# The last expert's result in column halves at the end of a perceiver layer

## The chip, the cores and the metric

One Trainium2 chip, one of its cores. The metric is the device time of one execution in microseconds; the time before is 551.2 us, the median of three runs (550.33 to 552.48).

## What is computed

One layer in three steps, each added to the residual: a cross attention of 256 latent rows (512 wide) over 25088 context rows with one small projection, an attention block whose projections are attentions over learned tokens, and a mixture of eight experts of which each row uses two. Only the last step touches the change:

```python
scores = jnp.einsum('btd,ed->bte', x, gate_w)
topk_scores, topk_idx = jax.lax.top_k(scores, 2)
topk_probs = jax.nn.softmax(topk_scores, axis=-1)
total_probs = jnp.sum(one_hot(topk_idx, 8) * topk_probs[..., None], axis=-2)
h12 = jnp.einsum('btd,ehd->bteh', x, w12)
h1, h2 = (h12[..., :1024], h12[..., 1024:])
hidden = silu(h1) * h2
expert_out = jnp.einsum('bteh,edh->bted', hidden, w3)
y = jnp.sum(total_probs[..., None] * expert_out, axis=-2)
x = x + y
```

x has 256 rows of 512, all in float32.

## The kernel before

The code is written for each engine on its own, with semaphores between them, and each engine runs its instructions in the order in which they are written. TensorE (PE) multiplies, ScalarE (ACT) and VectorE (DVE) round and subtract, SyncE (SP) issues the loads and the two stores of the result.

Float32 products are made of three rounded ones. Each operand is split into a high part (rounded to fp32r, by ACT) and a low part (what the rounding left, by DVE), and the products high by high, high by low and low by high are summed in PSUM.

In the mixture, the rows that chose an expert (at most 128) are gathered by a product with a 0/1 matrix `sel`, and its result is added back by a product with the transposed matrix `selT`, the scatter. The two accumulator banks `acc_b` (bank 2 and bank 3, one for each 128 rows of x) hold the sum over all eight experts. A kernel branch for the case in which an expert has more than 128 rows isn't run here.

An expert's weights come in 12 units of 128 x 1024, each split into a high and a low part in a ring of four (`w_split[:, i % 4]`). Units 0 to 7 make the hidden values (L1053), units 8 to 11 the down product (L1086): each of the four holds two blocks of 128 hidden places by 512 output columns, and each block takes three matmuls of 512 columns, so 24 matmuls write `y_b`, which is bank 1. PE waits for `part_low` (DVE has written the low part of a unit) and `hidT_low` (hidden values turned and split), and raises `part_used` once for each unit; ACT splits unit i only when unit i - 4 is used.

After the down product of an expert, ACT writes `y_hi`, the result times its routing weight and rounded (L1487, it waits for `part_used`), DVE writes `y_lo` (L2026, waits for `y_high`), and PE scatters with four matmuls of 512 columns (L1030 and L1031: high and low part, for each of the two row tiles; it waits for `y_low`). For experts 0 to 6 the next expert's eight hidden units stand between the down product and the scatter. Behind the last expert nothing stands between: down product, `y_hi`, `y_lo`, scatter, and then DVE adds each accumulator bank to its row tile of `xres` (L2050), each addition releasing one store of 256 KB (L366). DVE waits before both additions for the last scatter as a whole (L2048).

Of the kernel before, what the change touches and what calls it, by code (L numbers as in the profile page):

```python
# [5 lines left out]
F32 = mybir.dt.float32  # L6
F32R = mybir.dt.float32r
ALU = mybir.AluOpType
# [9 lines left out]
def perceiver_layer(nc, x, ctxT, wi, Wo, bo, qKT, qV, kKT, kV, vKT, vV, pKT, pV, fKT, fV, w12T, w3T, gateT, out):  # L18
# [29 lines left out]
    with ExitStack() as ctx:  # L48
# [187 lines left out]
        def ev(name):  # L236
            if name not in events:
                events[name] = sem(name)
            return events[name]
# [243 lines left out]
        def _(pe):  # L483
# [531 lines left out]
            def turn_sel(e):  # L1015
# [7 lines left out]
                                         start=(st == 0), stop=(st == ST - 1))  # L1023
                last.then_inc(ev("sel_turned"), 2)

            def scatter(e, b, start=False, stop=False):

                pe.wait_ge(ev("y_low"), e + 1)
                for st in range(ST):
                    pe.matmul(acc_b[st], selT[:, b, st, :], y_hi, start=start, stop=False)  # L1030
                    last = pe.matmul(acc_b[st], selT[:, b, st, :], y_lo, start=False, stop=stop)  # L1031
                last.then_inc(ev("scattered"), 1)

            def sparse_expert(e, b, first=False, last_one=False):

                if not first:
                    pe.wait_ge(ev("xg_high"), e - b + 2)
                    pe.wait_ge(ev("xg_low"), e - b + 2)
                if b:

                    pe.wait_ge(ev("selT_out"), e + 1)
                    pe.wait_ge(ev("weights_ready"), e + 1)
                x_hi, x_lo = (xg[:, part, :, b * CAP:(b + 1) * CAP] for part in range(2))
                for i in range(2 * KC):
                    k, half = i // 2, i % 2
                    if first and i % KC == 0:
                        pe.wait_ge(ev("xg_high"), i // KC + 1)
                        pe.wait_ge(ev("xg_low"), i // KC + 1)
                    pe.wait_ge(part_low, 12 * e + i + 1)
                    w = w_split[:, i % 4]  # L1050
                    for n, (lhs, part) in enumerate(((x_hi, 0), (x_hi, 1), (x_lo, 0))):
                        for h in range(2):
                            last = pe.matmul(SB[2 * half + h], lhs[:, k, :], w[:, part, 512 * h:512 * (h + 1)],  # L1053
                                             start=(k == 0 and n == 0), stop=(k == KC - 1 and n == 2))
                    last.then_inc(part_used, 1)

                def turn_hidden(half):
                    pe.wait_ge(ev("hid_made"), 2 * e + half + 1)
                    if not (first and half == 0) and not (b == 0 and half):
                        pe.wait_ge(ev("hidT_low"), 2 * e + half)  # L1060
                    for c in range(4):
                        last = pe.transpose(hidden_bank(b, half)[:, c * P:(c + 1) * P], hid_rows[:, half, c * P:(c + 1) * P], ident[:])  # L1062
                    last.then_inc(ev("hid_turned"), 1)

                if not first:
                    scatter(e - 1, 1 - b, start=isinstance(e, int) and e == 1)
                turn_hidden(0)

                if b == 0:
                    if first:  # L1070
                        pe.wait_ge(ev("route_parts"), 1)
                    turn_sel(e)
                elif not last_one:
                    if isinstance(e, int) and e == 1:
                        pe.wait_ge(ev("sel_ready"), 2)
                    gather(e + 1)
                turn_hidden(1)
                for i in range(2 * KC, 12):
                    pe.wait_ge(part_low, 12 * e + i + 1)
                    if i % 2 == 0:  # L1080
                        pe.wait_ge(ev("hidT_low"), 2 * e + (i - 8) // 2 + 1)
                    w = w_split[:, i % 4].rearrange("p a (j n) -> p a j n", n=C)
                    for jj in range(2):
                        j = 2 * (i - 8) + jj
                        for n, (a, part) in enumerate(((0, 0), (0, 1), (1, 0))):
                            last = pe.matmul(y_b, hidT[:, a, j, :], w[:, part, jj, :], start=(j == 0 and n == 0),  # L1086
                                             stop=(j == HT - 1 and n == 2))
                    last.then_inc(part_used, 1)
# [3 lines left out]
            with pe.If(crowded < 1):  # L1092
                sparse_expert(0, 0, first=True)
                sparse_expert(1, 1)
                with pe.Fori(2, E - 3, 2) as e:
                    sparse_expert(e, 0)
                    sparse_expert(e + 1, 1)
                sparse_expert(E - 2, 0)
                sparse_expert(E - 1, 1, last_one=True)
                scatter(E - 1, 1, stop=True)  # L1100
            with pe.Else():
                turn_dense()
                dense_expert(0, 0)
# [7 lines left out]
        def _(act):  # L1111
# [339 lines left out]
            def sparse_expert(e, b, first=False, last_one=False):  # L1451
                def silu(half):
                    act.wait_ge(part_used, 12 * e + 7 + half)
                    act.activation(sil_g[:, half, :], SB[2 * half], ACT.Silu).then_inc(silu_ready, 1)

                def hidden_high(half):
                    act.wait_ge(ev("hid_turned"), 2 * e + half + 1)
                    act.activation(hidT[:, 0, 4 * half:4 * half + 4, :].rearrange("p j t -> p (j t)"), hidden_bank(b, half),
                                   ACT.Copy).then_inc(ev("hidT_high"), 1)

                if b == 0:

                    act.wait_ge(ev("sel_ready"), 1 if isinstance(e, int) and e == 0 else 2)
                    if not isinstance(e, int) or e:
                        act.wait_ge(ev("sel_turned"), e)
                    act.activation(sel_now, sel[:, :, bass.ds(e, 2), :].bitcast(F32), ACT.Copy).then_inc(ev("sel_staged"), 2)
                if first:
                    act.activation(warm, eps_col, ACT.Silu)
                for i in range(4, 10):
                    high(e, b, i)  # L1470
                silu(0)
                silu(1)
                hidden_high(0)
                high(e, b, 10)
                hidden_high(1)
                high(e, b, 11)
                if b == 0:
                    act.wait_ge(ev("sel_turned"), e + 2)
                    act.activation(selT.rearrange("p e s t -> p (e s t)"), SB[0], ACT.Copy).then_inc(ev("selT_out"), 2)
                elif not last_one:  # L1480
                    gathered_high(e + 1)
                if not last_one:
                    for i in range(4):
                        high(e + 1, 1 - b, i)
                act.wait_ge(part_used, 12 * e + 12)
                act.wait_ge(ev("weights_ready"), e - b + 2)
                act.activation(y_hi, y_b, ACT.Copy, scale=place_weight[:, b:b + 1]).then_inc(ev("y_high"), 1)  # L1487
# [21 lines left out]
        def _(dve):  # L1509
# [468 lines left out]
            def low(e, b, i):  # L1978
                low_part(e, b, i).then_inc(part_low, 1)
# [6 lines left out]
            def sparse_expert(e, b, first=False, last_one=False):  # L1986
# [33 lines left out]
                if not last_one:  # L2020
                    for i in range(4):
                        low(e + 1, 1 - b, i)
                dve.wait_ge(ev("y_high"), e + 1)
                if b == 0:
                    dve.wait_ge(ev("weights_ready"), e + 2)
# [4 lines left out]
            with dve.If(crowded < 1):  # L2030

                dve.memset(most, 0.0).then_inc(part_low, 1)
                low(0, 0, 1)
                gathered_first_low(0)
                low(0, 0, 2)
                gathered_first_low(1)
                low(0, 0, 3)
                sparse_expert(0, 0, first=True)
                for e in range(5, E):
                    last = select(e)  # L2040
                last.then_inc(ev("sel_ready"), 1)
                sparse_expert(1, 1)
                with dve.Fori(2, E - 3, 2) as e:
                    sparse_expert(e, 0)
                    sparse_expert(e + 1, 1)
                sparse_expert(E - 2, 0)
                sparse_expert(E - 1, 1, last_one=True)
                dve.wait_ge(ev("scattered"), E)  # L2048
                for st in range(ST):
                    dve.tensor_tensor(xres[:, st, :], xres[:, st, :], bank[2 + st], ALU.add).then_inc(  # L2050
                        ev("x_added"), ST * (E - 1) + 1 if st == 0 else 1)
            with dve.Else():
# [40 lines left out]
```

## Time and profile before

| | |
|---|---|
| time, median of three runs | 551.2 us (550.33 to 552.48) |
| time of the profiled execution | 552.37 us |
| its span, first to last instruction | 550.6 us |
| mean granted TensorE clock | 0.978 of full speed |
| PE busy | 509.6 us, 93% of the span |
| DVE busy | 419.7 us, 76% |
| ACT busy | 328.4 us, 60% |

All durations of the sections below come from the one profiled execution. It lies 1.77 us above its span, and 1.17 us above the median of the runs. Line numbers (L1086) are those of the kernel before.

### The profile page before, as it was taken

The page shows a single profiled execution, that of the slowest core. Times are in us where ns is not written, and L with a number is a line of the kernel's source. Part 1 is how long each engine was busy: PE and PEld are TensorE (multiplying, and loading weights), DVE is VectorE, ACT ScalarE, POOL GpSimd, SP SyncE. Part 2 cuts the span into 40 slices and gives each one's busy share as a digit, 9 for nine tenths or more (in the row PEclk, how much of TensorE's full clock was granted, in tenths as well). Part 3 has the DMA queues.
Part 4 walks back from the last instruction along what each step waited for, and adds up shares of the span by engine and source line. Part 5 has one row for each costly group of instructions (what it writes and reads, how often), then busy time and mean ns, then how long its engine had stood idle before and what let it go on. Part 6 is the DMA issues. An engine that isn't in the chain of part 4 may idle for free.

```text
span 550.6 us, 11108 instructions
## 1 busy us (share of the span) xinstructions
PE 509.6 (93%) x4215; PEld 345.9 (63%) x4215; DVE 419.7 (76%) x708; ACT 328.4 (60%) x639; POOL 34.7 (6%) x105
## 2 busy tenths in 40 slices
PE   5989999999999987689998989898799999999995
PEld 1434444444454444479866777687688888888873
DVE  2277778777877786958574876998898998998984
ACT  2445544554455445546574636876587788778772
POOL 2000001111110101000312000000000000000000
PEclk9999999999999997899999999998999999999998
DMA  8899898888987400506420302558867987986001
GB/s 332 325 347 397 303 340 323 325 320 334 377 339 265 164 1 2 202 29 230 154 78 1 141 13 80 227 197 331 311 233 280 389 318 250 364 323 210 0 2 40
DMA packets 35937, 122.45 MB, mean 222 GB/s; under 512 B 2609, under 2 KB 2609, under 8 KB 31282
## 3 DMA queue, kind: packets, MB, share of 16 engines
q1 hardware_dynamic: 35602, 121.27, 59.3%
q8 instruction: 34, 0.56, 0.4%
q10 hardware_dynamic: 288, 0.52, 0.3%
q14 instruction: 13, 0.11, 0.1%
HBM read 121.26 MB, written 0.52 MB: 221 GB/s over the span
## 4 chain that ended last, share of the span: by engine, by line
PE 45%; DVE 11%; ACT 4%; issue 2%; DVEq 0%; POOL 0%; ACTq 0%
PE score_banks L1053 15%; PE bank L1086 8%; PE score_banks L662 2%; PE score_banks L713 2%; DVE w_split L1832 2%; PE score_banks L862 2%; PE bank L672 1%; PE score_banks L886 1%; PE score_banks L1009 1%; PE bank L862 1%; PE bank L1062 1%; PE bank L662 1%; PE bank L536 1%; ACT w_split L1362 1%; ACT arena L1367 1%
## 5 line engine op out<-in xcount | busy, mean ns | idle before, releaser
L1132 ACT ACTIVATE xprobs<-score_banks,small 128x512 f32<-128x512 f32 (+1 forms) x104 | 67.9, 664 | 98.2 <-DVEq L1564 69.3
L1689 DVE TENSOR_TENSOR w_split<-arena,w_split 128x1024 fp32r<-128x1024 f32 x96 | 114.0, 1220 | 6.2 <-ACT w_split L1263 4.2
L1263 ACT ACTIVATE w_split<-arena 128x1024 fp32r<-128x1024 f32 x96 | 100.7, 1060 | 14.6 <-PE score_banks L1053 9.9
L490 PE MATMUL bank<-arena,wi_sb 128*64 128x512 f32 (+1 forms) x400 | 91.9, 600 | 6.4 <-DMA arena<-in_ctxT 6.4
L1053 PE MATMUL score_banks<-w_split,xg 128*128 128x512 f32 x384 | 88.9, 390 | 1.0 <-issue 1.0
L1573 DVE STREAM_TRANSPOSE xprobsT<-xprobs 128x1024 f32<-128x1024 f32 (+1 forms) x52 | 61.6, 1184 | 34.1 <-ACT xprobs L1132 32.7
L1053 PEld LDWEIGHTS score_banks<-w_split,xg 128*128 128x128 f32 x384 | 71.7, 188 | 16.9 <-ACT xg L1432 1.3
L1545 DVE TENSOR_REDUCE small<-score_banks 128x2 f32<-128x1024 f32 (+1 forms) x52 | 57.2, 1138 | 15.0 <-PE score_banks L521 15.0
L490 PEld LDWEIGHTS bank<-arena,wi_sb 128*64 128x64 f32 x400 | 26.6, 138 | 54.9 <-issue 53.6
L521 PE MATMUL score_banks<-k_full,hT 64*32 64x256 f32 (+1 forms) x1664 | 50.0, 372 | 5.3 <-ACT xprobs L1132 4.1
L536 PE MATMUL bank<-xprobsT,v_rows 128*64 128x256 f32 x392 | 48.5, 390 | 0.0
L1086 PE MATMUL bank<-w_split,hidT 128*128 128x512 f32 x192 | 46.6, 399 | 0.9 <-DVE hidT L1995 0.9
L536 PEld LDWEIGHTS bank<-xprobsT,v_rows 128*64 128x64 f32 x392 | 28.4, 140 | 24.3 <-issue 14.0
L521 PEld LDWEIGHTS score_banks<-k_full,hT 64*32 64x32 f32 x1664 | 27.8, 108 | 24.4 <-issue 12.9
L1086 PEld LDWEIGHTS bank<-w_split,hidT 128*128 128x128 f32 x192 | 36.1, 192 | 8.8 <-issue 1.5
L1832 DVE TENSOR_TENSOR w_split<-arena,w_split 128x1024 fp32r<-128x1024 f32 x16 | 19.1, 1220 | 4.6 <-ACT w_split L1362 4.2
L886 PE MATMUL score_banks<-w_split,fT_hi 128*128 128x512 f32 x64 | 20.2, 397 | 2.2 <-DVE fT_lo L1826 1.3
L1132 ACT ACTIVATION_READ_ACCUMULATOR xprobs<-score_banks,small 128x1 f32 x104 | 21.3, 205 | 0.0
L1362 ACT ACTIVATE w_split<-arena 128x1024 fp32r<-128x1024 f32 x16 | 16.6, 1065 | 1.6 <-PE score_banks L886 1.4
L1656 DVE TENSOR_TENSOR w_split<-arena,w_split 128x1024 fp32r<-128x1024 f32 x14 | 16.6, 1218 | 1.1 <-ACT w_split L1245 1.0
L1115 ACT ACTIVATE k_full<-bank 128x512 f32<-128x512 f32 (+1 forms) x25 | 14.8, 593 | 1.9 <-PE bank L490 1.9
L1245 ACT ACTIVATE w_split<-arena 128x1024 fp32r<-128x1024 f32 x16 | 16.0, 1050 | 0.0
(303 smaller groups left out, 724.8 us busy)
## 6 DMA issues: line engine op xcount, KB each, us to landing
arena<-in_ctxT SPq DMA_DIRECT2D x23, 2048.0 KB, 8.9
arena<-in_w12T SPq DMA_DIRECT2D x32, 1024.0 KB, 5.0
arena<-in_w3T SPq DMA_DIRECT2D x16, 1024.0 KB, 5.6
arena<-in_fKT SPq DMA_DIRECT2D x4, 1024.0 KB, 8.0
arena<-in_fV SPq DMA_DIRECT2D x4, 1024.0 KB, 5.3
arena<-in_ctxT SPq DMA_DIRECT2D x4, 512.0 KB, 6.1
arena<-in_Wo SPq DMA_DIRECT2D x1, 2048.0 KB
arena<-in_kKT SPq DMA_DIRECT2D x1, 1024.0 KB, 11.0
```

What stands on the lines that cost most here:

```text
L490: last = pe.matmul(kp_bank[b][DH * h:DH * (h + 1), 0:half], wi_sb[:, k, :], ctx_buf[:, b, k, h * half:(h + 1) * half], start=(k == 0), sto ...
L521: last = pe.matmul(score_banks[32 * i:32 * (i + 1), 2 * p + h, 256 * q:256 * q + blocks * group], q_scaled[rows, 32 * qb:32 * (qb + 1)], g ...
L536: last = pe.matmul(of_bank[DH * h:DH * (h + 1), 0:T], v_rows[par][:, part, j * P + DH * h:j * P + DH * (h + 1)], xprobsT[par][:, :, 32 * b ...
L886: last = pe.matmul(FB[0][st], probs_part[:, n, :], w_split[:, g % 4, part, (n % 2) * C:(n % 2 + 1) * C], start=(n == 0 and a == 0), stop=( ...
L1053: last = pe.matmul(SB[2 * half + h], lhs[:, k, :], w[:, part, 512 * h:512 * (h + 1)], start=(k == 0 and n == 0), stop=(k == KC - 1 and n = ...
L1086: last = pe.matmul(y_b, hidT[:, a, j, :], w[:, part, jj, :], start=(j == 0 and n == 0), stop=(j == HT - 1 and n == 2))
L1132: act.activation(xprobs[:, qb, 0:2 * width].rearrange("p (h n) -> p h n", h=2), score_banks[:, 2 * p:2 * p + 2, 256 * q:256 * q + width], ...
L1263: act.activation(w_split[:, i % 4, 0, :], raw, ACT.Copy).then_inc(part_high, 1)
L1545: dve.tensor_reduce(neg_chunk[:, 4 * st + 2 * p:4 * st + 2 * p + 2], banks[:, :, :, 0:width], AX.XY, ALU.max, negate=True).then_inc(max_st ...
L1573: dve.transpose(xprobsT[b][:, tiles, 0:width], xprobs[:, tiles, 0:width]).then_inc(probs_turned, 1)
L1689: return dve.tensor_tensor(w_split[:, i % 4, 1, :], raw, w_split[:, i % 4, 0, :].bitcast(F32), ALU.subtract)
L1832: dve.tensor_tensor(w_split[:, g % 4, 1, :], ffv_raw(g % (NFT // 2)), w_split[:, g % 4, 0, :].bitcast(F32), ALU.subtract).then_inc(ev("ffv ...
```

## The change

It touches only the last expert, and of it only what follows the hidden values. The down products of its units 8 to 11 are written in column halves: columns 0 to 255 go to bank 1, columns 256 to 511 to the second of the score banks, `SB[1]`, whose last reader in this expert is DVE's product that makes the hidden values. PE walks units 8 and 9 for the first half and then for the second, then units 10 and 11 in the same way. It no longer raises `part_used` after units 8 and 9; it raises it by two after units 10 and 11 of the first half and by two again after those of the second. ACT and DVE write `y_hi` and `y_lo` by halves, and PE scatters by halves, the first half for both row tiles, then the second. `scattered` is raised after each row tile of the second half, and DVE adds a row tile when that tile's count is reached.

```diff
+            y_half = [bank[1][:, 0:C // 2], SB[1][:, 0:C // 2]]
+            def down_in_halves(e):
+                for units, ends in (((8, 9), False), ((10, 11), True)):
+                    for c in range(2):
+                        for i in units:
+                            if c == 0:
+                                pe.wait_ge(part_low, 12 * e + i + 1)
+                                if i % 2 == 0:
+                                    pe.wait_ge(ev("hidT_low"), 2 * e + (i - 8) // 2 + 1)
+                            w = w_split[:, i % 4].rearrange("p a (j n) -> p a j n", n=C)
+                            for jj in range(2):
+                                j = 2 * (i - 8) + jj
+                                for n, (a, part) in enumerate(((0, 0), (0, 1), (1, 0))):
+                                    last = pe.matmul(y_half[c], hidT[:, a, j, :], w[:, part, jj, c * C // 2:(c + 1) * C // 2],
+                                                     start=(j == 0 and n == 0), stop=(j == HT - 1 and n == 2))
+                        if ends:
+                            last.then_inc(part_used, 2)
+            def scatter_halves(e, b):
+                for c in range(2):
+                    cols = slice(c * C // 2, (c + 1) * C // 2)
+                    pe.wait_ge(ev("y_low"), e + c + 1)
+                    for st in range(ST):
+                        pe.matmul(acc_b[st][:, cols], selT[:, b, st, :], y_hi[:, cols], start=False, stop=False)
+                        last = pe.matmul(acc_b[st][:, cols], selT[:, b, st, :], y_lo[:, cols], start=False, stop=(c == 1))
+                        if c:
+                            last.then_inc(ev("scattered"), 1)
...
@@ PE, sparse_expert and what follows it
                 turn_hidden(1)
+                if last_one:
+                    down_in_halves(e)
+                    return
...
-                scatter(E - 1, 1, stop=True)
+                scatter_halves(E - 1, 1)
@@ ACT, sparse_expert
+                if last_one:
+                    for c in range(2):
+                        act.wait_ge(part_used, 12 * e + 10 + 2 * c)
+                        if c == 0:
+                            act.wait_ge(ev("weights_ready"), e - b + 2)
+                        act.activation(y_hi[:, c * C // 2:(c + 1) * C // 2], (bank[1], SB[1])[c][:, 0:C // 2], ACT.Copy,
+                                       scale=place_weight[:, b:b + 1]).then_inc(ev("y_high"), 1)
+                    return
@@ DVE, sparse_expert and what follows it
+                if last_one:
+                    for c in range(2):
+                        cols = slice(c * C // 2, (c + 1) * C // 2)
+                        dve.wait_ge(ev("y_high"), e + c + 1)
+                        dve.scalar_tensor_tensor(out=y_lo[:, cols], in0=(bank[1], SB[1])[c][:, 0:C // 2], scalar=place_weight[:, b:b + 1],
+                                                 in1=y_hi[:, cols].bitcast(F32), op0=ALU.mult,
+                                                 op1=ALU.subtract).then_inc(ev("y_low"), 1)
+                    return
...
-                dve.wait_ge(ev("scattered"), E)
                 for st in range(ST):
+                    dve.wait_ge(ev("scattered"), E + st)
                     dve.tensor_tensor(xres[:, st, :], xres[:, st, :], bank[2 + st], ALU.add).then_inc(
```

## Rows read from the trace of the kernel before

**Rows 1.** The page: busy us (share of the span) and instructions of each engine.
```profile
PE 509.6 (93%) x4215; PEld 345.9 (63%) x4215; DVE 419.7 (76%) x708; ACT 328.4 (60%) x639; POOL 34.7 (6%) x105
```

**Rows 2.** Chain that ended last, 537 us to the end: start us, us, what.
```profile
537.72 0.63 PE bank L1062 x4
538.35 5.48 PE bank L1086 x24
543.83 0.02 issue
543.85 0.70 ACT y_hi L1487
544.55 0.03 issue
544.57 0.76 DVE y_lo L2026
545.33 0.04 issue
545.38 0.50 PE bank L1030
545.88 0.24 PE bank L1031
546.12 0.23 PE bank L1030
546.35 0.25 PE bank L1031
546.60 0.03 issue
546.63 0.02 DVEq L2048
546.65 0.04 issue
546.70 0.11 DVE xres L2050
```

**Rows 3.** Timeline from 538 us: start us, us, instruction, tile, xcount, [idle before <-releaser].
```profile
538.88 1.05 ACT L1263 ACTIVATE w_split<-arena 128x1024 fp32r<-128x1024 f32 x1
539.01 0.69 DVE L1995 TENSOR_TENSOR hidT<-bank,hidT 128x512 fp32r<-128x512 f32 x1
539.96 1.22 DVE L1689 TENSOR_TENSOR w_split<-arena,w_split 128x1024 fp32r<-128x1024 f32 x1 [0.26 <-ACT w_split L1263]
543.85 0.69 ACT L1487 ACTIVATE y_hi<-bank,small 128x512 fp32r<-128x512 f32 x1 [3.92 <-PE bank L1086]
544.57 0.75 DVE L2026 SCALAR_TENSOR_TENSOR y_lo<-bank,small,y_hi 128x512 fp32r<-128x512 f32 x1 [3.39 <-ACT y_hi L1487]
546.70 1.28 DVE L2050 TENSOR_TENSOR xres<-xres,bank 128x512 f32<-128x512 f32 x2 [1.37 <-PE bank L1031]
547.41 0.96 SPq L366 DMA_DIRECT2D out_x<-xres  x2
```

**Rows 4.** Chain, 252 to 268 us: 48 matmuls of 256 columns twice.
```profile
254.93 5.75 PE score_banks L713 x48
261.56 5.75 PE score_banks L713 x48
```

**Rows 5.** L713: engine, op, xcount, duration ns min/median/max, start us, forms.
```profile
L713 PEld LDWEIGHTS score_banks<-ET_k,w_split x48: 187/192/192, 254.7 to 260.3; 128*128 128x128 f32 x48
L713 PE MATMUL score_banks<-ET_k,w_split x48: 278/283/363, 254.7 to 260.4; 128*128 128x256 f32 x48
```

**Rows 6.** Timeline of PE from 496 us: the gather, first and last of eight pairs.
```profile
496.38 0.48 PE L1009 MATMUL score_banks<-sel,row_hi 128*128 x2
...
498.12 0.41 PE L1009 MATMUL score_banks<-sel,row_lo 128*128 x2
498.36 0.60 PE L1062 MATMUL bank<-ident,arena 128*128 128x128 f32 x4
```

**Rows 7.** ACT by line and shape: xcount | busy us, mean ns | idle before.
```profile
L1310 ACT ACTIVATE arena<-bank,small 128x256 f32<-128x256 f32 x3 | 1.5, 485 | 0.0
L1267 ACT ACTIVATE arena<-bank,small 128x512 f32<-128x512 f32 x2 | 1.4, 689 | 2.9 <-DVE small L1694 2.8
L1120 ACT ACTIVATE v_rows<-bank 128x256 f32<-128x256 f32 x1 | 0.4, 384 | 0.0
```

**Rows 8.** DVE by line and shape, columns as before.
```profile
L1757 DVE TENSOR_TENSOR hT<-bank,hT 128x256 f32<-128x256 f32 x4 | 1.7, 425 | 3.6 <-PE bank L784 3.6
L1591 DVE SCALAR_TENSOR_TENSOR o_acc<-o_acc,small,bank 128x128 f32<-128x128 f32 x22 | 6.7, 344 | 4.3 <-DVE small L1562 3.8 <-PE bank L548 0.4
L2026 DVE SCALAR_TENSOR_TENSOR y_lo<-bank,small,y_hi 128x512 fp32r<-128x512 f32 x8 | 6.0, 745 | 3.4 <-ACT y_hi L1487 3.4
```

**Rows 9.** Windows: PE busy, PEld, DVE, ACT, POOL, granted clock, DMA share, GB/s.
```profile
538.30:543.90 5.60, 5.51 (x25) 4.21 (x23) 2.63 (x3) 1.60 (x3) 0.00 (x0) 1.00 0.00 0
544.00:546.70 2.70, 1.21 (x4) 0.67 (x4) 0.76 (x2) 0.54 (x1) 0.00 (x0) 1.00 0.03 6
```

**Rows 10.** DMA from 540 us: issues, KB each, us to landing; and the instruction queue.
```profile
out_x<-xres SPq DMA_DIRECT2D x2, 256.0 KB, 2.1
q8 instruction: 2, 0.03, 1.3%
```

## The prediction

> **What bounds the kernel now.** I read the page first: PE is busy for 93% of the span [rows 1], so nearly everywhere PE's own work is the bound, and a change to one expert of eight can only matter where PE is not the bound or where its work grows. Next the chain of waits at the end [rows 2], because the change touches nothing before 538 us. There the reader sees a stretch unlike the rest: from 538.35 to 543.83 PE runs the 24 down products, and then three engines take turns, each idle while another works. ACT rounds (0.70), DVE subtracts (0.76), PE scatters (0.50 + 0.24 + 0.23 + 0.25 = 1.22), and only then DVE adds and the stores go out. From the end of the down product, 543.83, to the start of the additions, 546.70, are 2.87 us, of which 2.68 are these three steps and 0.19 handovers. The windows [rows 9] say that PE has the full clock (1.00) in both stretches, so durations taken elsewhere at full clock hold here. Last the timeline [rows 3]: the two additions take 1.28 us together, and SP issues the first store at 547.41, right behind the first; each lands 2.1 us after its issue [rows 10]. Everything behind the additions therefore moves with them.
>
> **Down product.** Removed are 24 matmuls of 512 columns, 5.48 / 24 = 0.228 us each. Added are 8 blocks x 3 x 2 halves = 48 of 256 columns, each with its own weight load, so 24 loads more. The nearest row has the same count and width, with a 128x128 load for each: L713 runs 48 in 5.75 us, twice, 0.120 each [rows 4]. So the down product takes 5.75 instead of 5.48: **+0.27**. The bounds: half of 0.228 is 0.114 (then 5.48, +0.00), and the gather's 16 matmuls of 256 columns take 1.98 us up to the next op, 0.124 each [rows 6] (then 5.94, +0.46). I take L713, which is 48 in a row like this.
>
> The Trainium skill's page "TensorE: Matmul & The Clock Gate", section "Back-to-back issue gap", says that the spacing of load-and-matmul pairs comes from both; section "LDWEIGHTS (loading the stationary operand)" prices a load of 128 columns at 128 / 1.2 = 107 ns, and the gap of 256 columns is 109 ns by its formula. If the load weren't hidden, that would be an estimate of 216 ns a pair, 10.4 us for the 48 and the change slower; if it is hidden, 5.2 us. The row of 0.120 stands near the second and speaks for the load being hidden.
>
> The waits inside it: unit 10 is first needed after 24 half matmuls, at 538.35 + 24 x 0.120 = 541.2, unit 11 six later, at 541.9 (before: 541.1 and 542.5). The hidden values' second low part is done at 539.01 + 0.69 = 539.70, and the low part of unit 11, the last, at 539.96 + 1.22 = 541.18 [rows 3]. So no wait, with 0.75 us to spare. Not raising `part_used` after units 8 and 9 holds up nobody: ACT's last two splits wait for units 6 and 7, and no further expert follows.
>
> The first half is complete 12 matmuls before the end, 1.44 us. With ACT and DVE steps as below its `y_lo` takes 0.02 + 0.48 + 0.03 + 0.48 + 0.04 = 1.05 us, and is ready 0.39 us before PE has finished the second half. Its four scatter matmuls (4 x 0.12 = 0.48) follow at once and end 0.57 us before the second `y_lo` is ready. The first half costs the path nothing, and the cover would be gone only if one of these steps grew by 0.4 us.
>
> **Rounding and subtracting, second half.** ACT with a per-row operand from a PSUM bank takes 485 ns for 256 columns and 689 for 512 [rows 7], 204 less; for `y_hi` that is 0.69 - 0.20 = 0.48. The low bound is the plain copy, 384. **-0.21.** DVE: no row has this operation at 256 columns. The same operation takes 344 at 128 and 745 at 512 [rows 8], so 344 + 128 x 401 / 384 = 478 by interpolation; a tensor-tensor of 256 columns takes 425, the low bound. I take 0.48, so 0.75 - 0.48 = **-0.27**. As high bound of the two steps together I keep a saving of 0.40.
>
> **Scatter, second half.** Now four matmuls of 256 columns, and the additions wait for tile 0 alone, that is for two. The first after a pause shows its whole latency: 0.50 here at 512 columns [rows 2]; at 256 the longest of L713 is 363 ns [rows 5], the same as 0.50 less 0.12 up to 0.02. So tile 0 is ready after 0.37 + 0.12 = 0.49 instead of 1.22: **-0.73**. Of it about 0.48 is the second tile (two matmuls of 512) that the additions no longer wait for. Tile 1 is ready 0.24 later, inside the first addition of 0.64 [rows 3], so the second addition follows without a gap, as before.
>
> **Additions and stores.** Still two additions of 512 columns and two stores of 256 KB, in the same order, on the same queues. They start earlier by the whole sum and take as long. DVE and PE now work at the same time on two different banks. I cost that at nothing.
>
> **The sum.** 0.27 - 0.21 - 0.27 - 0.73 = -0.94. The lowest ends give 0.00 - 0.30 - 0.32 - 0.74 = -1.36, the highest 0.46 - 0.40 - 0.72 = -0.66. Against the profiled execution's own 552.37 us this gives 551.4. That execution lies 1.17 above the median of the runs; the same difference at the median gives 551.2 - 0.9 = **550.3 us**, 0.17% less. A measurement of this kernel can tell about 0.5%, 2.8 us, from no change, and its three runs spread over 2.15 us. So this is a gain that hardly shows: the time comes out as the same, and only the tail of the trace shows what was won.
>
> **Rivals.**
> First, the gain is eaten by a new wait: the halves bring forward the need for unit 11, and the slack is 0.75 us against 1.28 before (542.46 - 541.18). If the splits on ACT and DVE ran later by 1.7 us, PE would wait 0.94 inside the down product and the time would be 551.2. For it speaks only that they work while PE does; against it that they are done at 541.18 with nothing behind them, and that neither engine gets more work before that. Also here: the second addition, or the stores, set the end on their own. The two stores land 2.1 us after issue and the issues are spaced by the additions; nothing shows a floor. Time 550.7 to 551.3.
>
> Second, on the other side, the weight load isn't hidden behind a half matmul. Every load shows 187 to 192 ns in the trace, longer than the 0.120 spacing [rows 5]. If the load of these high and low hidden parts set the pace at 0.19, the down product would take 48 x 0.19 = 9.1 us, 3.6 more. The ready time of tile 0 would be 0.07 later, and the rest keeps its gain: 3.64 - 0.48 - 0.66 = +2.5, so 553.7, slower by 0.45%. The change breaks even where 48 pairs take 5.48 + 1.21 = 6.69, that is at 0.139 a pair; from there it loses. Against it stand both stretches of L713 at 0.120 and the gather at 0.124, whose loads are just as long.
>
> Third, PE's code grows by 24 + 4 = 28 matmuls and 28 loads in a stretch with no loop, and a fetch of instructions could fall into the tail. In the last 10 us the instruction queue has two packets [rows 10] and the chain shows no gap beside them. The Trainium skill's page "Runtime: NRT & Kernel Launch", section "Instruction fetch mechanics", calls a crossing of a block boundary mostly hidden. If one did stall PE, the nearest bound is the longest gap that this chain could hide, none; a stall of 1 to 2 us would give 551.4 to 552.4, or no change.
>
> Fourth, faster by more than 0.5%: nothing on the path is long enough. The whole stretch from 543.83 to 546.70 is 2.87 us; only the scatter of the runs could bring it.
>
> **How the numbers follow.** The forecast, -0.7 to -1.4 us, has 0.72. The first rival has 0.07, the third 0.06, both within 0.5%, and the second 0.05. 0.10 is left for a shift of the whole kernel that this trace doesn't show, half to either side. Faster by over 0.5% (under 548.4): 0.05. Slower by over 0.5% (over 554.0): 0.07, of which 0.02 is the second rival with loads somewhat worse than 0.19. Within: 0.88. The mechanism alone would give 549.8 to 550.5; the range takes in the spread of the runs, about 1.1 us to each side of their middle, and the case with no gain: 548.8 to 552.1.
>
> **What would show it.** In the trace after: 48 half matmuls from the first to the last in about 5.75 us without a gap in the middle (over 6.7 the second rival is right; a gap after the 24th or the 30th, the first). ACT's first `y_hi` about 1.4 us before PE ends. Half steps of 0.48 and 0.48. PE's first four scatter matmuls right behind the down product, a pause of about 0.6, four more. The first addition some 0.14 us (the handovers) behind the second of these, 1.66 us after the end of the down product instead of 2.87. From the first matmul of the down product to the first addition 7.4 us instead of 8.35. The prediction is wrong if that distance shrinks by less than 0.6 or more than 1.4 us, or if the median moves by over 0.5%.

## The result and the profile after

Over eleven runs of each the changed kernel has a median of 549.4 us (548.89 to 551.47), the kernel before 550.94 (549.95 to 552.65); the ratio is 0.9971, 95% interval 0.9957 to 0.9985. By the ratio that is 1.6 us less, 0.8 to 2.4 (the two medians differ by 1.5); the forecast was 0.9. The profiled execution took 548.89 us with a span of 547.2, against 552.37 and 550.6 before.

The chain that ended last in the changed kernel (start us, us, what), to be read against [rows 2]:

```profile
535.61 1.43 PE bank L1041 x12
537.04 1.44 PE score_banks L1041 x12
538.48 1.44 PE bank L1041 x12
539.92 1.45 PE score_banks L1041 x12
541.37 0.02 issue
541.39 0.48 ACT y_hi L1524
541.88 0.02 issue
541.90 0.49 DVE y_lo L2069
542.40 0.04 issue
542.44 0.39 PE bank L1052
542.83 0.13 PE bank L1053
...
543.05 0.23 DVE xres L2100
```

From the first down product to the first addition are 543.05 - 535.61 = 7.44 us, against 546.70 - 538.35 = 8.35 before. All 48 half matmuls stand in four groups of twelve without a gap; the two half steps take 0.48 and 0.49; the addition starts behind the second scatter matmul. This chain gives 0.91 us of the 3.4 by which the two profiled spans differ. The rest lies outside it: the down product itself starts 2.74 us earlier, and 0.2 to 0.3 us are given back at the stores (from the end of the last addition to the end of the span are 2.6 us before and 2.9 in the changed kernel). Both have experiments below.

The timeline of the changed kernel shows the cover of the first half and the stores (columns as in [rows 3]):

```profile
539.95 0.47 ACT L1524 ACTIVATE y_hi<-bank,small 128x256 fp32r<-128x256 f32 x1 [2.76 <-PE bank L1041]
540.46 0.49 DVE L2069 SCALAR_TENSOR_TENSOR y_lo<-bank,small,y_hi 128x256 fp32r<-128x256 f32 x1 [2.02 <-ACT y_hi L1524]
...
541.55 0.28 PE L1053 MATMUL bank<-y_lo,selT 128*128 128x256 f32 x1
...
543.05 1.28 DVE L2100 TENSOR_TENSOR xres<-xres,bank 128x512 f32<-128x512 f32 x2 [0.67 <-PE bank L1053]
543.77 1.28 SPq L366 DMA_DIRECT2D out_x<-xres  x2
```

ACT starts the first half 1.42 us before PE ends. The last of the first half's four scatter matmuls starts at 541.55, while ACT rounds the second half (541.39 to 541.87). The additions take 1.28 us as before. The issue of the two stores takes 1.28 us where [rows 3] has 0.96: the second issue alone is longer.

### The profile page after: what moved, and what is told of

Its sections match the earlier page's. It is cut to its first block, busy times and chain, and to the rows that moved or that the text cites. A ratio compares the mean times of both kernels' runs of the same rounds, so it can differ in the third digit from the quotient of the medians.

```text
span 547.2 us, 11166 instructions
## 1 busy us (share of the span) xinstructions
PE 507.7 (93%) x4243; PEld 346.1 (63%) x4243; DVE 419.8 (77%) x709; ACT 328.7 (60%) x640; POOL 34.5 (6%) x105
## 4 chain that ended last, share of the span: by engine, by line
PE 45%; DVE 11%; ACT 4%; issue 2%; DVEq 0%; POOL 0%; ACTq 0%
PE score_banks L1084 15%; PE bank L1120 7%; PE score_banks L662 2%; PE score_banks L713 2%; DVE w_split L1874 2%; PE score_banks L862 2%; PE bank L1093 1%; PE bank L672 1%; PE score_banks L886 1%; PE score_banks L1009 1%; PE bank L862 1%; PE bank L662 1%; PE bank L536 1%; ACT w_split L1396 1%; ACT arena L1401 1%
## 5 line engine op out<-in xcount | busy, mean ns | idle before, releaser
L1120 PE MATMUL bank<-w_split,hidT 128*128 128x512 f32 x168 | 41.6, 405 | 0.9 <-DVE hidT L2037 0.9
L1120 PEld LDWEIGHTS bank<-w_split,hidT 128*128 128x128 f32 x168 | 32.2, 195 | 8.1 <-issue 1.5
```

## Experiments: the tail, step by step

Each of the first four changes one thing in the last expert. "Distance" is always that from the first down product to the first addition: 8.35 us before, 7.44 changed. It hardly depends on what happened earlier in the execution: it is 7.44 to 7.46 us in all five profiles of versions that keep the changed kernel's tail up to the additions, and 8.35 in both profiles that keep the tail of the kernel before.

**Only the down products in halves.** The halves go to two adjacent banks, and one instruction over both rounds them. The edit is shown against the changed kernel; DVE's wait before the additions is that of the kernel before.

```diff
-            y_half = [bank[1][:, 0:C // 2], SB[1][:, 0:C // 2]]
+            y_half = [SB[0][:, 0:C // 2], SB[1][:, 0:C // 2]]
-                scatter_halves(E - 1, 1)
+                scatter(E - 1, 1, stop=True)
...
@@ ACT, DVE: y_hi and y_lo in one instruction each, in the last expert from
+ score_banks[:, 0:2, 0:C // 2]
```

> Only the last expert's down products are halved (two banks, columns 0 to 255 and 256 to 511); the rounding, the subtraction, the scatter and the wait before the additions are whole, as before. My theory (the tail is a sum of the steps on the path): 48 half matmuls in 5.75 us against 5.48, so the distance from the first down product to the first addition grows from 8.35 to 8.62 us, and the time is 0.3 us over the kernel before. The rival that the change's gain comes mostly from ahead of the down product (a shift of TensorE's clock that any change of code brings): the distance is the same 8.6, but the median lies below the kernel before, by 0.4 or more, with a mean granted clock of 0.983 in most runs.

```profile
536.92 5.76 PE score_banks L1041 x48
542.70 0.69 ACT y_hi L1521
543.42 0.76 DVE y_lo L2060
545.53 0.11 DVE xres L2084
```

The distance is 545.53 - 536.92 = 8.61 us. The 48 matmuls take 5.76, so halving by itself costs 0.28. The median is 551.26 against 550.41 (ratio 1.0007, 0.9993 to 1.002): no gain without the steps behind, and against the rival, which had the median lower by 0.4 or more.

**Only the row tiles.**

```diff
-                last.then_inc(ev("scattered"), 1)
+                    if stop:
+                        last.then_inc(ev("scattered"), 1)
+                if not stop:
+                    last.then_inc(ev("scattered"), 1)
...
-                dve.wait_ge(ev("scattered"), E)
                 for st in range(ST):
+                    dve.wait_ge(ev("scattered"), E + st)
```

> The kernel before with one edit: the last scatter signals each row tile, and the first addition waits for the first tile only. Theory of the sum: the first tile is ready after 0.50 + 0.24 = 0.74 us instead of 1.22, so the distance from the first down product to the first addition is 8.35 - 0.48 = 7.87 us and the time 0.5 us less than before. If reading one accumulator bank while TensorE writes the other slowed either, the additions would take over 1.28 us or the second pair of matmuls over 0.48. The rival that the gain is a shift ahead of the down product expects a median lower by more than 0.5.

```profile
535.77 5.48 PE bank L1089 x24
542.80 0.50 PE bank L1030
543.30 0.24 PE bank L1031
543.63 0.45 DVE xres L2053
```

The distance is 7.86 us, 0.49 less. In this profile the two additions take 1.28 us as before while PE fills the second bank. More than half of the change's gain on the path is this edit, which adds a wait and no matmul, copy or addition. The median, 550.24 (ratio 0.9993, 0.9978 to 1.0009), can't show 0.5 us.

**The column half outermost**, all four units for one half and then for the other.

```diff
-                for units, ends in (((8, 9), False), ((10, 11), True)):
+                for units, ends in (((8, 9, 10, 11), True),):
```

> The changed kernel with the column half as the outermost loop: all four units for columns 0 to 255, then all four for the rest. Unit 11 is needed after 18 half matmuls, 2.16 us after the first, but its low part is ready 2.83 us after it in the changed kernel. My theory: TensorE waits 0.6 to 0.7 us in front of unit 11, the down product takes 6.4 instead of 5.75, and the distance from the first down product to the first addition is 8.1 instead of 7.44. The first half is then finished even earlier, which gains nothing. If the order didn't matter (the rival that preparation isn't near the path at all), the distance stays 7.4.

```profile
536.80 1.06 ACT w_split L1297
537.86 0.02 issue
537.88 1.24 DVE w_split L1731
539.12 0.04 issue
539.16 0.98 PE bank L1041 x6
540.14 2.90 PE score_banks L1041 x24
```

Now the preparation of unit 11 is on the chain. The turning ends at 536.28 and the first addition starts at 544.72, so the distance is 8.44, 0.3 more than I expected. The wait is as forecast: the low part is ready 2.84 us after the start against a need at 2.16. What I had left out is the restart. The six matmuls behind the wait take 0.98 us where six in a row take 0.72, so the first after a pause costs 0.26 more. With it, 7.44 + 0.68 + 0.26 = 8.38, and 0.04 are the handover in front of the restart. The median, 550.70 against 550.41 (ratio 1.0007, 0.9993 to 1.0022), shows no gain. So the rival of a new wait inside the down product is real, and the order of the change, two units at a time, is what keeps it away.

**The column half innermost**, so that the first half has no lead.

```diff
+                        for n, (a, part) in enumerate(((0, 0), (0, 1), (1, 0))):
+                            for c in range(2):
+                                last = pe.matmul(y_half[c], hidT[:, a, j, :], w[:, part, jj, c * C // 2:(c + 1) * C // 2],
...
+                                if j == HT - 1 and n == 2:
+                                    last.then_inc(part_used, 2)
```

> The changed kernel with the column half as the innermost loop: each weight block is multiplied for both halves at once, so the first half is complete one matmul (0.12 us) before the second instead of 1.44. My theory: ScalarE's first half step ends 0.36 after the down product, its second at 0.84, so VectorE's second ends at 1.33 instead of 1.02, and the distance from the first down product to the first addition is 7.44 + 0.35 = 7.8. That prices the lead of the first half. The rival that the lead is worth nothing (the steps pipeline anyway): 7.4 to 7.5.

The turning ends at 536.32, the first addition starts at 544.12: 7.80 us. The lead of the first half is worth 0.36. The length came out as expected, but the chain runs otherwise: it goes from the first half's rounding and subtraction through its four scatter matmuls (543.03 to 543.77) straight to the second half's. The second `y_lo` is ready at 543.37, before PE is free for it. So without the lead PE's scatter of the first half is in the way as well; without it the first tile would be ready about 0.1 us earlier, an estimate (543.37 + 0.04 + 0.39 + 0.13 = 543.93 against 544.02 in the chain). The median of 551.00 (ratio 0.9997, 0.9978 to 1.0016) can't show it.

## Experiments: what lies ahead of the tail

Windows of 4 us of the kernel before, for PE: start:end and length, PE busy (x instructions), granted clock as a share of 2.4 GHz, DMA share, GB/s.

```profile
206.00:210.00 4.00, 1.25 (x66) 0.90 0.00 0
210.00:214.00 4.00, 3.37 (x24) 0.50 0.01 2
214.00:218.00 4.00, 4.00 (x87) 0.75 0.01 4
...
226.00:230.00 4.00, 1.64 (x10) 0.96 0.81 274
230.00:234.00 4.00, 3.17 (x9) 0.50 1.01 416
234.00:238.00 4.00, 3.71 (x13) 0.69 0.23 96
```

and of the changed one:

```profile
206.00:210.00 4.00, 1.44 (x65) 0.67 0.02 4
210.00:214.00 4.00, 4.00 (x18) 0.50 0.00 2
214.00:218.00 4.00, 4.00 (x85) 0.98 0.00 0
...
226.00:230.00 4.00, 2.11 (x8) 0.72 1.02 369
230.00:234.00 4.00, 3.72 (x15) 0.85 0.92 389
234.00:238.00 4.00, 2.59 (x14) 1.00 0.01 2
```

Around 210 and around 230 us the clock falls to half (1.2 of 2.4 GHz) for some microseconds, after stretches in which PE paused (busy 1.25 and 1.64 of 4 us before), in both kernels and in code that the change doesn't touch. What differs is where in the work the low stretch falls. Before, the second one holds the first twelve matmuls of L662 almost whole (4.95 us); in the changed kernel it is nearly over when they begin (3.06):

```profile
232.32 4.95 PE score_banks L662 x12
```

```profile
231.21 3.06 PE score_banks L662 x12
```

The first is the chain of the kernel before, the second of the changed one. The same windows show a third low stretch near 400 us. The lines are of the kernel before (two), the changed kernel (two) and the version with halves only (one):

```profile
372.00:376.00 4.00, 4.00 (x19) 0.63 0.99 404
396.00:400.00 4.00, 3.87 (x20) 0.61 0.69 244
```

```profile
392.00:396.00 4.00, 3.90 (x18) 0.50 0.74 251
396.00:400.00 4.00, 4.00 (x14) 0.69 0.13 19
```

```profile
396.00:400.00 4.00, 3.71 (x25) 1.00 0.65 232
```

The version with halves only has no third stretch at all (its granted clock is 1.00 from 240 us on). Its chain shows what one costs: from the second stretch of 48 matmuls of L713 to its down product it takes 274.9 us (262.07 to 536.92), against 277.1 in the changed kernel (258.54 to 535.61) and 276.8 in the kernel before (261.56 to 538.35), about 2 us more with the third stretch. So the 2.74 us by which the down product starts earlier in this pair of executions are made up of 1.11 that are there when the matmuls of L662 begin, 1.9 from the second low stretch, and 0.3 that the third gives back. The question was whether the change has a part in it.

**The changed kernel once more**, with no edit.

> The changed kernel once more, for its distribution over runs. The 35 runs of the kernel before fall in two groups: mean granted clock 0.982 to 0.986 with spans of 547.8 to 549.6 us (median 548.5), and clock 0.978 with spans of 550.1 to 551.0 (11 of 35). Ten of eleven runs of the changed kernel had 0.983. Theory (the change gives 0.9 to 1.0 us, the rest of the measured 1.5 is which group the runs fell in): runs of clock over 0.98 have a median span of 547.4 to 547.7, and some runs fall in a group 2 to 3 us above it, as often as in the kernel before, one in three to one in ten. The rival that the change itself keeps the clock up: again nearly no run in the upper group.

This time its median was 551.21 us against 550.77 (ratio 0.9995, 0.9978 to 1.0012): no gain. All runs of the study together, by the mean granted clock of each:

```
kernel    clock              runs   median us   from      to
before    0.978                36     552.3
before    0.982 and over       76     550.4     549.36    552.62
changed   0.979 to 0.981        8     551.4     551.18    551.88
changed   0.982 and over       15     549.4     548.75    549.80
```

One in three runs of the kernel before is in the slower group (the first and third row), of the changed kernel 1 of 11 and then 7 of 12. My expectation of at most one in three in the second was too low, but it settles the matter: the change doesn't keep the clock up (8 of 23 runs against 36 of 112). The first comparison had met few low-clock runs of one kernel and the second many. Within the groups the changed kernel is faster by 0.8 and by 1.0 us (drawing anew from the runs of the higher group gives 0.7 to 1.3 as 95% interval; the runs come from several chips). The higher group is itself a mixture: 34 runs of the kernel before and 13 of the changed one have 0.982 or 0.983, with medians of 550.17 and 549.37, but 31 and only 2 have 0.986 or 0.987, where the kernel before has 550.83. At 0.982 and 0.983 alone the difference is 0.8 us (0.5 to 1.2). That is close to the forecast's 0.9.

The profiles, one for each version and two for the changed kernel, say what these levels are. At 0.978 and 0.979 (kernel before, ScalarE held) the second low stretch is long, 229 to 237 us, and there is a third, in two parts, 373 to 377 and 396 to 401. At 0.982 to 0.984 (the changed kernel in both profiles, row tiles only, no lead, column half outermost), and at 0.981 with TensorE held, the second is short, 228 to 232, and there is a third, about 391 to 399. At 0.986 and 0.987 (halves only, own banks) the second is long and the first twelve matmuls of L662 take 5.14 and 5.15 us, but there is no third.

**The kernel before with the second pause filled.** The products of the fillers aren't read.

```diff
-            keep_awake(SB[0], 8)
+            keep_awake(SB[0], 20)
             turn_rows(hln, [T6, T7], "h", [0])
```

> The kernel before with 20 instead of 8 filler matmuls (their result isn't read) in the pause before the normalised rows are turned, 225 to 229 us, where TensorE waits 2.36 us for VectorE and the granted clock then falls to 0.50. Theory: what separates the two groups of runs is where in this pause the clock falls; with the pause filled the clock stays at full speed from 226 to 240 us, the first twelve matmuls of L662 take 2.8 us instead of 3.1 to 4.95, no run shows a clock of 0.978, and the median is 0.5 to 1.5 us under the kernel before. Rival: the drop at 208 to 216 us sets the groups, then they stay as they are; or the fillers, if they run at half clock, delay the turning and the kernel is slower.

```profile
210.00:214.00 4.00, 3.60 (x16) 0.50 0.00 2
...
226.00:230.00 4.00, 3.72 (x23) 1.00 0.95 315
230.00:234.00 4.00, 2.40 (x11) 1.00 1.02 431
234.00:238.00 4.00, 2.59 (x14) 1.00 0.09 37
```

The first drop is there as before, the second is gone. The median is 549.63 us (548.63 to 550.4) against 550.77, ratio 0.9971 (0.9958 to 0.9985), and no run has 0.978. So with the second drop gone the slowest group is gone. But it isn't that drop alone that makes the group: the profiles at 0.986 and 0.987 have it too, and without a third, and the kernel before is 1.5 us faster at these levels than at 0.978. In this profile the third is also shorter, 392 to 397 us, so the experiment doesn't separate the two. The twelve matmuls still took 3.02 us in this profile, not 2.8; other runs of it may differ, and only one was profiled.

**The changed kernel with the same fillers.**

> The changed kernel with the 20 filler matmuls, to weigh the change with the clock's second drop taken away; the kernel before with the same fillers had a median of 549.63 us (12 runs, 548.63 to 550.4). Theory: the path to the last addition is 0.91 us shorter and 0.3 to 0.7 are given back at the store, so 0.2 to 0.7 us less: 548.9 to 549.4, and no run over 550.5. If the change were worth the 1.5 us first measured, the median is 548.1; if nothing, 549.6.

The median is 548.79 us (547.78 to 549.07) against 550.81, ratio 0.9956 (0.9941 to 0.9971). This is the lowest median of the study, 2.0 us under the kernel before by the medians, 2.4 by the ratio. Against the kernel before with the same fillers, measured on another chip, it is 0.84 us less. Drawing anew gives 0.2 to 1.6 for this difference, so it agrees with the 0.91 of the tail and with the 0.8 above, but doesn't fix the value. The median lies just under the expected 548.9 to 549.4. In this profile the tail behind the last addition is 2.8 us, 0.2 more than the 2.6 of the kernel before with fillers.

## Experiments: a shorter tail, and what the stores give back

**The last expert's sum in banks of its own, additions of 256 columns.**

```diff
+                        own = (bank[0], SB[0], SB[2], SB[3])[2 * c + st][:, 0:C // 2]
+                        pe.matmul(own, selT[:, b, st, :], y_hi[:, cols], start=True, stop=False)
+                        pe.matmul(own, selT[:, b, st, :], y_lo[:, cols], start=False, stop=True).then_inc(ev("scattered"), 1)
...
+                    for st in range(ST):
+                        then(dve.tensor_tensor(xres[:, st, :], xres[:, st, :], bank[2 + st], ALU.add))
                     for c in range(2):
...
+                        add_half(c, 0)
```

> The changed kernel with three further edits: the sum of experts 0 to 6 is added to the residual while TensorE still multiplies the last down product; the last expert's scatter goes to four banks of its own (half and row tile each); and the last additions are of 256 columns, the two of the first half between the rounding steps. Behind the second half's scatter stand two additions of 0.42 us instead of two of 0.64. Theory: from the first down product to the end of the last addition 8.36 us instead of 8.72, to the end of the first tile 7.9 instead of 8.08, and 0.2 to 0.35 us less in all than the changed kernel. If the early additions hold up VectorE's first half step, the second half's rounding starts late and the gain is gone.

```profile
544.72 0.75 DVE L2031 TENSOR_TENSOR xres<-xres,score_banks 128x256 f32<-128x256 f32 x2 [0.34 <-PE score_banks L1054]
545.17 1.39 SPq L366 DMA_DIRECT2D out_x<-xres  x2
```

From the first down product (537.21) to the end of the last addition are 8.26 us, against 8.72 in the changed kernel: 0.46 less, more than forecast, since two additions of 256 columns take 0.75 together. But the span ends 3.2 us after that addition, and 2.9 in the changed kernel. So 0.3 to 0.4 of the 0.46 are lost at the stores, and the median of 550.27 (ratio 0.999, 0.9976 to 1.0004) shows nothing.

**The same with the fillers.**

> The four-bank version with the 20 filler matmuls: the two gains lie in different places and add. Theory: median 1.8 to 2.8 us under the kernel before (547.6 to 548.6 us), with all runs within 1.5 us. If the fillers do nothing or harm, it stands at 1.2 under the kernel before or above.

549.03 us (548.13 to 549.54), ratio 0.9966 (0.9952 to 0.998), above the 547.6 to 548.6 expected. By the medians the two gains do add (1.1 for the fillers and 0.5 for the own banks against 1.7 for both); it is the own banks' share that is smaller than expected. Here the second store's issue takes 1.13 us and 3.4 us pass behind the last addition (544.14 to 547.5); the version without the own banks is as fast or faster.

**Who delays the second store.** In the profiles, with the time of a packet of the instruction queue against the first store's issue (read in steps of 0.1 us), and the duration of the second issue:

```
before -1.1, 0.36      before, fillers -1.1, 0.36  halves only -1.1, 0.36
tiles only -0.6, 0.36  no lead -0.5, 0.36          changed, fillers -0.4, 0.62
changed -0.4, 0.68     cols outer -0.4, 0.80       own banks -0.1, 0.97
changed again +0.1, 0.88                           own banks, fillers +0.1, 1.13
```

The second issue is longer in six of the eleven. The packet comes nearer to the issue as the stretch from the start of PE's last scatter to the first store's issue gets shorter: 2.0 us before, 1.3 in the changed kernel and with the column half outermost, 1.1 with banks of their own. Two experiments held back an engine each:

```diff
                 sparse_expert(E - 1, 1, last_one=True)
+                act.wait_ge(ev("x_added"), ST * E)
```

> The changed kernel with one edit: after its last y_hi ScalarE waits for the final addition before it leaves the mixture's branch. In four profiles so far SP's issue of the second store takes 0.68 to 1.13 us instead of 0.36 and the second transfer starts after a gap, and in these a packet of the instruction queue falls between 0.4 us before and 0.1 us after the first store's issue; where it falls 0.5 to 1.1 us before, the issue takes 0.36. Theory: the packet is fetched when ScalarE has finished, 1.5 to 2.0 us behind its last y_hi, and meets the store because the changed kernel has shortened what lies between. With ScalarE held, the packet comes after both stores are issued, the second issue takes 0.36, and from the end of the last addition to the end of the span are 2.6 us instead of 2.9 to 3.0. Rival (the packet belongs to TensorE or VectorE, or the slow issue has another cause): the second issue stays at 0.6 to 1.1.

```diff
                 scatter_halves(E - 1, 1)
+                pe.wait_ge(ev("x_added"), ST * E)
```

> The changed kernel with one edit: behind the last scatter TensorE waits for the final addition before it leaves the branch. If the instruction packet belongs to TensorE, it comes later and the second store's issue takes 0.36 us; if it is ScalarE's, as I think, nothing moves and the second issue takes 0.6 to 0.9 us as in the changed kernel.

```profile
L366 SPq DMA_DIRECT2D out_x<-xres x2: 366/440/513, 546.4 to 547.0; - x2
DMA to landing us min/median/max: 2.2/2.2/2.2
```

```profile
L366 SPq DMA_DIRECT2D out_x<-xres x2: 361/363/365, 544.2 to 544.8; - x2
DMA to landing us min/median/max: 2.1/3.0/3.8
```

The first is with ScalarE held, the second with TensorE held (duration of an issue min/median/max). I had laid the packet to ScalarE, and that fell: with ScalarE held it stays at -0.4, the second issue takes 0.51 (between the 0.36 and the 0.6 to 1.1 that the two theories had) and 2.7 us pass behind the last addition. With TensorE held it moves to +1.7 and the issue takes 0.36, so the packet is TensorE's. In all profiles in which TensorE isn't held it comes 0.9 to 1.4 us after TensorE's last wait is over, the wait for the last `y_low`. But holding it is no cure. The second store then lands 3.8 us after its issue, and 4.2 us pass from the last addition (544.77) to the end of the span (549.0). The median was 551.56 us (ratio 1.0013, 0.9994 to 1.0032), with ScalarE held 550.65 (0.9994, 0.9977 to 1.001).

> The four-bank version with the 20 filler matmuls, and both ScalarE and TensorE held until the final addition. Theory: the second issue takes 0.36 instead of 1.13 us, the tail behind the last addition 2.6 instead of 3.4 us; the median 0.4 to 0.8 us under the same version without the waits (which stood 1.7 under the kernel before), so 2.1 to 2.5 us under the kernel before, a ratio of 0.9955 to 0.9962. If the held engines make the end of the program later, that gain is not there.

Both held, in the four-bank version with fillers: 549.59 us (ratio 0.9976, 0.9964 to 0.9987). Without the waits it had been 549.03; the intervals of the two ratios overlap, so a loss of 0.5 isn't clear of the spread, but the hoped-for gain isn't there. The second issue takes 0.43 us, the second store lands 4.2 us after its issue, and 4.8 us pass behind the last addition, in a profiled execution that was the slowest of the twelve.

## Why the prediction was right

- **The down product, +0.27.** 5.76 us against 5.48, +0.28. The nearest row, L713 [rows 4], had the pace exactly, and with it the rival that each weight load (187 to 192 ns [rows 5]) sets the pace fell: 0.120 a pair, where the loss would begin at 0.139. The Trainium skill's "TensorE: Matmul & The Clock Gate", section "Back-to-back issue gap", says that load and matmul together set the spacing. This trace agrees with the load hidden behind the matmuls: the 0.120 are far under the prediction's estimate of 216 ns for the two in turn.
- **The half steps, -0.21 and -0.27.** 0.48 and 0.49 on the chain, against 0.70 and 0.76: -0.22 and -0.27. The interpolation for the operation without a row held.
- **The scatter, -0.73.** The first tile is ready 0.52 us after the start (0.39 + 0.13) instead of 1.22: -0.70. I had taken 0.49.
- **The cover of the first half.** As worked out, 1.42 us of lead, and its scatter out of the way. The version without lead shows what it is worth (0.36). The version with more lead costs 1.0 us on the path, through the new wait.
- **The path as a whole.** 7.44 us where I wrote 7.4, the change -0.91 for -0.94. No wait in front of unit 10 or 11; the low part of unit 11 is ready 0.76 us before its need, where I had 0.75.
- **Additions and stores at nothing.** This was the weak step. The additions take the same time, but the stores don't simply move along: from the last addition's end to the end of the span are 2.6 us before, 2.9 and 3.0 in the two profiles of the changed kernel. I had looked for a fetch that stops TensorE, as the third rival, and it doesn't; no run shows a stall of 1 to 2 us. In its place the runs show TensorE's packet near the stores together with a longer second issue. How much of the 0.2 to 0.4 given back is due to it isn't shown.
- **The median.** 549.4 instead of 550.3 lies in the range, and that it moved by 1.5 and not by 0.9 was luck: which clock levels the eleven runs fell in. The second measurement gave no gain at all, and within a group of equal clock the difference is 0.8 to 1.0. I had given a shift of the whole kernel a chance and a spread of the runs, but no mechanism; it is the clock.

What stays open: how the instruction packet delays a store's issue (it was only moved, and only one profile was taken of each held version), why the tail behind the additions was 3.0 us in the version with halves only although its second issue took 0.36, why the second store lands so late when TensorE is held, and why runs of one kernel differ in where the clock's low stretches fall.

## What to carry to other kernels

In a tail where engines take turns, first ask for each wait whether it needs all it waits for: signalling the first row tile gave more than half of the gain on the path for one more wait. Halving the work pays where a neighbouring row shows that the pair of load and matmul keeps pace at half the width, and where the order leaves each half's operands time to arrive. A gain of one microsecond is read from a distance inside the trace; two medians of a dozen runs of the same kernel differed by 1.8 us here (549.4 and 551.21), so compare runs of equal granted clock, and look over the whole trace for low stretches before laying a group of runs to one of them.

## What the runs showed of the hardware

- Two additions of 256 columns from PSUM take 0.75 us together when the second waits for nothing, where one alone takes 0.42 and two of 512 take 1.28.
- The first matmul after a pause costs 0.26 us more than its place in a row, at 256 columns (0.39 against 0.12 to 0.13) and at 512 (0.50 against 0.24).
- The granted clock falls to half at about 207 to 218 us in every profile, at 227 to 238 in all without more fillers, and at 373 to 401 in all but two. The long second stretch costs 1.9 us against the short one and the third about 2, and runs of one kernel lie in groups up to 2 us apart. Twelve filler matmuls more in one pause took 1.1 us off the median.
- With TensorE held until the last addition the second store's issue took 0.36 us instead of 0.68, but the store landed 3.8 us after it instead of 2.4.
